# Issuing two weight loads from ScalarE's queue instead of SyncE's, at the start of an eight-core kernel

### What is the reference?

```python
xn = layernorm(x)
approx_up = xn @ up_w.T                       # the projection
delta = xn @ gate_w.T - local_point           # the distance
s = approx_up @ local_approx_output.T
for m in 1..6:
    d = exp(m*log|delta| - discount[m-1]) * (sign(delta) if m odd)
    s += (d * approx_up * (|delta| <= 2.5 if m > 4)) @ fuse_weight[:, :, m-1].T
s += (silu(xn @ ffn_gate_w.T) * (xn @ ffn_up_w.T)) @ ffn_down_w.T        # units B
g = silu((silu(xn @ gate_w2.T) * (xn @ up_w2.T)) @ down_w2.T)            # units A, integers times scales
out = x + s * g
```

### What was edited?

The two loads of the distance's weights leave SyncE's program and become the first instructions of ScalarE's; the load of the projection's weights stays on SyncE, now directly behind the two loads of x. The semaphores and everything that waits on them are as before.

```diff
-LOCAL_PARTS = DISTANCE_HALVES + (PROJECTION,)
...
             for i in range(RT):
                 sp.dma_start(xrow[:, i, :], x[i * P:(i + 1) * P, :]).then_inc(s_x[i], 16)
-            for n, part in enumerate(LOCAL_PARTS):
-                sp.dma_start(lraw[:, part], wlocal[:, part]).then_inc(s_local[n], 16)
+            sp.dma_start(lraw[:, PROJECTION], wlocal[:, PROJECTION]).then_inc(s_local[2], 16)
             def third(u, p):
                 sp.dma_start(target(u)[:, PARTS[p]], source(u)[:, PARTS[p]]).then_inc(s_part[u][p], 16)
...
+            for n, part in enumerate(DISTANCE_HALVES):
+                act.dma_start(lraw[:, part], wlocal[:, part]).then_inc(s_local[n], 16)
             act.wait_ge(s_eps, 1)
             act.activation(unused[:, 0:1], eps[:, :], ACT.Sqrt)
```

### What does the profiler show before the change?

The page is one execution under the profiler, slowest core; times in us unless marked ns, Lnnn a source line. Parts: engine busy times, 40 slices in busy tenths (PEclk is TensorE's granted clock), DMA queues, the critical chain, the costliest instruction groups (busy, mean ns, idle before and its releaser), DMA issues.

```text
span 104.3 us, 1888 instructions; the slowest of 8 cores (103.5 to 104.3 us)
## 1 busy us (share of the span) xinstructions
PE 99.2 (95%) x689; PEld 85.4 (82%) x689; DVE 72.3 (69%) x153; ACT 52.9 (51%) x114; POOL 5.9 (6%) x15
## 2 busy tenths in 40 slices
PE   5999969999999999999999999999999999999980
PEld 4759969978978988898789898889887889888870
DVE  0596789729983997985795965497577796512571
ACT  5185775619444649654863773646556734230000
POOL 2092700000000000000000000000000000000000
PEclk9999999999999999999999999999999999999999
DMA  2978999999999999999999999996000000000202
GB/s 37 288 155 231 284 348 306 324 324 347 338 313 325 295 324 331 343 310 349 336 329 349 321 333 335 338 310 224 39 0 0 6 0 0 3 0 0 101 7 94
DMA packets 6344, 22.67 MB, mean 217 GB/s; under 512 B 832, under 2 KB 1344, under 8 KB 6336
## 3 DMA queue, kind: packets, MB, share of 16 engines
q1 hardware_dynamic: 6336, 22.57, 67.4%
HBM read 22.04 MB, written 0.52 MB: 216 GB/s over the span
## 4 chain that ended last, share of the span: by engine, by line
PE 83%; DMA 10%; DVE 1%; SPq 1%; ACT 1%; issue 0%; DVEq 0%
PE gate L518 24%; PE turned L608 24%; PE up L518 24%; DMA raw<-in_wB 7%; PE turned L616 7%; DMA xrow<-in_x 3%; PE up L616 1%; PE gate L616 1%; SPq L214 1%; DVE wlo L381 1%; PE turned L624 1%; ACT whi L292 1%; DVE late L493 0%; SPq L220 0%; DVE xn L508 0%
## 5 line engine op out<-in xcount | busy, mean ns | idle before, releaser
L381 DVE TENSOR_TENSOR wlo<-raw,whi 128x512 fp32r<-128x512 f32 x30 | 19.8, 686 | 6.6 <-ACT whi L292 6.3
L331 ACT ACTIVATE hhi<-h 128x256 fp32r<-128x256 f32 x24 | 10.0, 417 | 24.3 <-DVE h L459 24.2
L292 ACT ACTIVATE whi<-raw 128x512 fp32r<-128x512 f32 x30 | 17.7, 620 | 5.5 <-DMA raw<-in_wB 5.4
L608 PE MATMUL turned<-wdown,hhi 128*128 128x512 f32 x28 | 11.7, 417 | 0.0
L608 PE MATMUL turned<-wdown,hlo 128*128 128x512 f32 x28 | 11.0, 393 | 0.0
L459 DVE SCALAR_TENSOR_TENSOR h<-up,vecs,sg 128x256 f32<-128x256 f32 x14 | 6.7, 481 | 6.0 <-PE up L518 4.9
L472 DVE TENSOR_TENSOR hlo<-h,hhi 128x256 fp32r<-128x256 f32 x24 | 10.0, 418 | 1.0 <-ACT hhi L331 1.0
L389 DVE TENSOR_SCALAR wint<-raw 128x1024 f16<-128x1024 int32 x14 | 9.6, 683 | 0.0
L285 ACT ACTIVATE wdown<-raw 128x512 fp32r<-128x512 int32 x14 | 8.6, 617 | 0.0
L518 PE MATMUL gate<-xhi,wint 128*128 128x256 f16 x56 | 8.5, 275 | 0.0
L518 PE MATMUL up<-xlo,wint 128*128 128x256 f16 x56 | 8.4, 273 | 0.0
(11 more groups left out here) (122 smaller groups left out, 189.5 us busy)
## 6 DMA issues: line engine op xcount, KB each, us to landing
raw<-in_wA SPq DMA_DIRECT2D x14, 768.0 KB, 13.1
raw<-in_wB SPq DMA_DIRECT2D x7, 768.0 KB, 12.8
raw<-in_wB SPq DMA_DIRECT2D x9, 256.0 KB, 8.1
fraw<-in_wfuse SPq DMA_DIRECT2D x3, 512.0 KB, 16.3
xrow<-in_x SPq DMA_DIRECT2D x2, 256.0 KB, 3.1
lraw<-in_wlocal SPq DMA_DIRECT2D x2, 128.0 KB, 3.3
lraw<-in_wlocal SPq DMA_DIRECT2D x1, 256.0 KB, 5.4
fraw<-in_wfuse SPq DMA_DIRECT2D x1, 256.0 KB, 11.7
```

The costliest lines, as they stand in the source:

```text
L292: act.activation(whi[:, b % WB, PARTS[p]], raw[:, u % RAW, PARTS[p]], ACT.Copy).then_inc(s_whi[p], 1)
L331: act.activation(hhi[:, u % HB, :], h32[:, u % 2, :], ACT.Copy).then_inc(s_hhi, 1)
L381: dve.tensor_tensor(wlo[:, b % WB, part], raw[:, u % RAW, part], whi[:, b % WB, part].bitcast(F32), ALU.subtract).then_inc(s_wlo[p], 1)
L608: ins = pe.matmul(acc[i][:, :], h[:, u % HB, i * P:(i + 1) * P], w, start=(n == 0 and p == 0), stop=(last and p == len(passes) - 1))
```

### What were the times without the change?

| what | us |
|---|---|
| median of 3 timed runs | 119.53 |
| the three runs | 106.48, 119.65, 119.53 |
| the profiled execution, its own time | 106.08 |
| its span, slowest core (all: 103.5 to 104.3) | 104.3 |
| PE busy in that span | 99.2 (95%) |
| DVE busy | 72.3 (69%) |
| ACT busy | 52.9 (51%) |
| POOL busy | 5.9 (6%) |
| q1 (all the kernel's loads and stores), share of 16 engines | 67.4% |
| mean granted TensorE clock of that core | 1.000 |

### Did it help?

New time over old: 1.0268, so slower.

The changed kernel takes 109.83 us (median of five runs), the kernel before 106.81 us (median of five, timed beside it): a ratio of 1.0268, 95% interval 1.021 to 1.0326. It is 2.7% slower. The 119.53 us ahead of the prediction was the median of three runs, two of which had fallen at a level some 13 us higher that both kernels show at times; the ratio leaves those runs out.

A forecast was written before the change was run, and what follows sets the result against it. TensorE was taken to bound the kernel from 14.31 us on, behind an opening chain through x and wB. With 0 gained and 0.2 us lost, the median of before plus 0.2 us gave 119.7 us, range 105.9 to 120.4 us.

The forecast's parts named there:

- no change: Whole kernel: 0 gained, 0.2 us lost on 104.3 us of span; within 2% had chance 0.93.
- Nothing is gained, since GpSimd had never waited for the distance's weights: Opening, GpSimd: it turned to these weights at 6.09 us without waiting for their DMA, so earlier landing gains 0.
- ScalarE's later table load is hidden: Opening, ScalarE: table load moves from 0.73 to about 1.6 us, ends near 2.9, before the wait for mv until 4.59.
- x is held back, by 0.3 us for the first part, at most 0.7 us: Opening, load of x: 256 KB now travel beside it at some 350 GB/s, delaying it up to 0.7 us, estimated 0.3.
- SyncE's issues of wB: Opening, SyncE after its wait for x: these issues move by x's estimated 0.3 us delay, part of it made good.
- The path by the first float weights (wB): Opening: load of x, SyncE's wait, wB's issues, its 7.73 us load, high part 0.64 us, low part 0.70 us.
- The strongest way to the other side: Opening and following units: x 0.7 us late, TensorE waits until 2.4 us are gone, 121.9 us; slower over 2%, chance 0.04.
- The time, 119.7 us: Whole kernel: forecast as the median of before plus 0.2 us, range 105.9 to 120.4 us spanning both levels.

### Why was the prediction wrong?

The prediction said "no change": nothing gained, 0.2 us lost. The kernel became 2.7% slower (ratio 1.0268, interval 1.021 to 1.0326). The main cause is that the 256 KB of the distance's weights, asked for at 0.73 us beside x instead of behind it, made x land late: on the slowest core x's second tile took 6.17 us from issue to landing where on that core it had taken 3.8, TensorE stood idle for 3.5 us, and its clock was then granted at half for almost 7 us.

- *Nothing is gained, since GpSimd had never waited for the distance's weights.* Right for core 0, from which it was read. On cores 6, 1 and 5 GpSimd had waited for them, 0.3, 0.5 and 1.1 us, and on 1 and 5 the chain of waits ran by them. These waits went, and nothing came of it, as VectorE took up x's second tile 1.1 to 3.2 us later there.
- *ScalarE's later table load is hidden.* Right: on the slowest core it ended at 2.93 us, and ScalarE next waited for the mean and variance until 5.29 us.
- *x is held back, by 0.3 us for the first part, at most 0.7 us.* This is the step that failed first. The 0.7 us came from bytes over rate, 256 KB at 350 GB/s. VectorE took up the second tile 0.2 to 3.2 us later, on six of eight cores by 2.06 us or more, and the first tile 0.3 to 2.9 us later. With the kernel before and 256 KB more loaded beside x (rows of x once again, issued by ScalarE), the loss was much the same (ratio 1.0251); with the distance ahead of x's second tile on a single queue it was larger (1.0383), and on one core the packets that began from 4 to 6 us carried only 43 and 19 GB/s. With ScalarE's issue of the distance's loads held to 2.25 us, the second tile was taken up by 5.33 us on every core of the profiled execution and the ratio fell to 1.0134; two of its four executions still had a late core or two (108.40 and 110.09 us, the others 106.85). With each tile of x first on a queue of its own and the distance's loads right behind, x was still late on four of eight cores (ratio 1.0203), so the order alone isn't it. What counts is the moment of the bytes, and not the queue.
- *Only the first tile's landing was followed to its end, to SyncE's issues of wB.* What the second tile sets free was asked nowhere. VectorE's program puts the second tile's statistics before the first tile's reciprocal, so the transposes of the first tile wait for the second: from 5.8 to 6.6 us before, up to 9.15 us after.
- *The path by the first float weights (wB), their load and their split, sets the end of the opening.* That was core 0's chain, and core 7's. On the six others it already ran by x or by the distance's and projection's weights, on two of them by x's second tile. After the change it ran by x's second tile on all eight, landing 4.3 to 6.6 us after its issue, and TensorE's wait of 0.8 us for the low part (wlo) on core 0 was gone. One core's chain had been taken for that of all.
- *The clock.* It wasn't in the sum at all. On the slowest core 4.1 us were lost: 2.3 us by transposes that started later (8.70 for 6.38 us) and 1.8 us in the way from there to the end (99.0 for 97.2 us). With 55 warm-up products instead of 23, to 9 us and more, and x as late, the clock stayed up. Three such cores then needed 96.8 us from the transposes to the end, and a fourth 98.4 with a wait of 1.1 us for a low part in it; the late cores of the changed kernel needed 98.1 to 99.0. So the clock is worth an estimated 1.0 to 1.9 us against the 97.1 us of its two cores that kept it.
- *The strongest way to the other side, x held back by 0.7 us and TensorE waiting again in the following units,* named the right sign and half the mechanism: x late and TensorE waiting again. But it priced the lateness at 0.7 us and looked for the rest in later units, which show no new waits.
- *The time, 119.7 us.* The measured 109.83 us lies inside the range (105.9 to 120.4 us), but that range was so wide that this says little. What counts is the difference: it was put at 0.2 us and was 3.0 us (109.83 for 106.81).

The Trainium skill, DMA: Bandwidth & Descriptors, section "Issuing engines are not separate DMA queues", says that loads issued by different engines run on the same 16 DMA engines and interleave, and that issuing from several saves only the time of the issuing. The runs agree: ScalarE's two issues saved SyncE 0.9 us, by which only the projection's load went sooner, and x paid for them.

What stays open is why x is late by far more than the added bytes take. Single packets of up to 2.0 us, and two microseconds on one core in which the packets that began carry 44 and 76 GB/s, stand in the kernel before too, there begun when x had landed. That the added bytes merely push x into such a stretch fits, but is argued and not shown, and what makes the stretch is not known. In three of the profiled runs (the issue placed behind the square root, x first on both queues, the distance in an array of its own) exactly one core of each of the pairs 0 and 1, 2 and 3, 4 and 5, 6 and 7 was late, and with x first on both queues the spans show it in all four executions. That suggests something that two cores share, but in the changed kernel itself both cores of two pairs were late, and no run was made on fewer cores. The Trainium skill, HBM Reference, section "Specifications (TRN2)", says that two NeuronCores share the bandwidth of one HBM domain; no run here shows that this is what stalled the packets.

### What carries over to other kernels?

Ahead of moving a load up, list every load that is in flight at that time and follow each to its last waiter, in the program order of the engine that takes it: an engine held by the second piece of an input may hold all that hangs on the first. Read the chain of waits on every core, as that of the slowest may be the exception. At the start of a kernel, where all cores ask for data at once, a load put beside the one on the critical path should be priced by how far landings scatter under load, not by its bytes over the rate. And where TensorE is kept warm with filler up to a certain moment, a delay beyond that moment can cost twice: once for itself, once for the clock. It did on six cores here; on two, where TensorE stood idle for 0.7 and 1.6 us, the clock stayed up.

### What did the runs show of the hardware?

- A DMA issue that stands behind an activation in ScalarE's program went at 1.06 us, during the table load of that activation (0.73 to 2.01 us); with a wait for the activation's semaphore it went at 2.25 us.
- 256 KB more in flight in the first 2 us moved VectorE's take-up of x's second tile by up to 3.2 us on some cores and 0.2 us on others of the same execution. Single packets of 2 KB took up to 2.7 us (changed kernel, core 6; up to 2.0 us before) where 84 ns is the median, and with loads outstanding the packets that began within one microsecond carried only 19 GB/s on core 3 of the run with a single queue.
- On core 3 of the changed kernel the clock fell to 1.2 GHz in the eighth microsecond, after idling from the last warm-up product at 5.25 us, and the half clock lasted through the fourteenth with TensorE busy from 9 us on. On core 0 the products ran at the slow rate with a granted clock of 1.00 in the record.
